# Second attention of a two-layer kernel: norm and transposes by halves inside the first feed-forward, values started in its tail, value bias added behind the division

## What was changed

The first eight tiles' rows are normalised and transposed in the up rounds of the feed-forward's second pass, ScalarE copying the transposes out. The values' weights are loaded before that pass, in two halves. Behind the last down matmul TensorE goes at once to the values: 16 groups (8 tiles by two halves of the columns), then the late eight transposes with eight groups between, then the projections and bounds in their old order with the last eight groups between the first of them. ScalarE, not VectorE, copies the values out, without the bias; it also does the norm of the second pass between them. Statistics and sums of the second pass alternate, the sum two tiles behind; the roots are taken tile by tile. The loop that alternates them is shared with the second feed-forward. The biases are loaded straight into columns, and the value bias is added to the attention's result by one more VectorE operation behind the multiplication by the reciprocal. `lnT1` is split by halves of the tokens, and buffers are placed anew for it.

```diff
-    g = k.s["g_p"]
+    if b == 0:
+        e.wait_ge(k.s["v_q1"], 64)
+        for h in range(2):
+            e.dma_start(out=k.vwT[h][:].rearrange("p (k m) -> p k m", m=512),
+                        in_=k.h["vwt"][:, h * 512:(h + 1) * 512].rearrange("(k p) m -> p k m", p=128)
+                        ).then_inc(k.s["w_v"], 16)
     for p in range(2):
         if b == 1:
             ff_rms_root(e, k, p)
-        for x, tt in enumerate(TILES):
-            n = (b * 2 + p) * 8 + x
...
-            e.tensor_scalar(k.nm[:, tt:tt + 1], mean, k.rs[:, tt:tt + 1], -1.0, ALU.mult,
-                            ALU.mult).then_inc(k.s["g_n"], 1)
+        for x in range(10 if b == 0 and p else 8):
+            if x < 8:
+                ff_root(e, k, b, p, x)
+            if b == 0 and p and x >= 2:
+                l1_root(e, k, 8 + x - 2)
+        if b == 0 and p == 0:
+            for n in range(8):
+                l1_root(e, k, n)
+def ff_root(e, k, b, p, x):
+    g, tt = k.s["g_p"], TILES[x]
+    n = (b * 2 + p) * 8 + x
+    e.wait_ge(k.s["v_ag"], n + 1)
...
+    e.tensor_scalar(k.nm[:, tt:tt + 1], mean, k.rs[:, tt:tt + 1], -1.0, ALU.mult,
+                    ALU.mult).then_inc(k.s["g_n"], 1)
...
                 mm.then_inc(k.s["t_up"], 1)
             if p == 0 and 3 <= hg < 11:
                 post_transpose(e, k, b, 5 + hg)
+            if b == 0 and p and 5 <= hg < 13:
+                l1_transpose(e, k, hg - 5)
         for oh in range(2):
             ff_down(e, k, b, f, p, oh)
...
         elif tt in (4, 5):
             if p:
                 e.wait_ge(*ff_taken(k, b, p - 1, 1, tt))
+                if b == 0:
+                    e.wait_ge(k.s["a_t1"], 8)
...
-        for x in range(8):
-            ff_half_stats(e, k, b, f, p, 1, x)
...
+        for x in range(8 + 2 * p):
+            if x < 8:
+                ff_half_stats(e, k, b, f, p, 1, x)
+            if p and x >= 2:
+                ff_add(e, k, b, f, 1, x - 2)
...
                 ff_normalise(e, k, b, f, 0, hc - 1)
+            if b == 0 and p and 10 <= hc < 26 and hc % 2 == 0:
+                l1_row(e, k, (hc - 10) // 2)
+            if b == 0 and p and 13 <= hc < 29 and hc % 2:
+                l1_turned(e, k, (hc - 13) // 2)
...
-    for x in range(8):
-        ff_normalise(e, k, b, f, 1, x)
+    if b == 1:
+        for x in range(8):
+            ff_normalise(e, k, b, f, 1, x)
...
+def l1_tile(n):
+    return n // 8 * 8 + TILES[n % 8]
+def l1_root(e, k, n):
+    t = l1_tile(n)
+    g, vv, rstd, nmr = k.s["g_lt"], k.small["ln1_vv"], k.small["ln1_rstd"], k.small["ln1_nmr"]
+    c = slice(t, t + 1)
+    e.wait_ge(k.s["v_mx"], n + 1)
+    e.tensor_scalar(vv[:, c], k.mvx[:, 2 * t + 1:2 * t + 2], EPS_LN, None, ALU.add).then_inc(g, 1)
+    e.wait_ge(g, 2 * n + 1)
+    e.tensor_tensor(rstd[:, c], vv[:, c], k.nhalf[:, 0:1], ALU.pow).then_inc(g, 1)
+    e.wait_ge(g, 2 * n + 2)
+    e.tensor_scalar(nmr[:, c], k.mvx[:, 2 * t:2 * t + 1], rstd[:, c], -1.0, ALU.mult,
+                    ALU.mult).then_inc(k.s["g_l1"], 1)
+def l1_row(e, k, n):
+    t = l1_tile(n)
+    e.wait_ge(k.s["g_l1"], n + 1)
+    if n >= 2:
+        e.wait_ge(k.s["t_tp"], LN_BASE["ln1"] + n - 1)
+    e.activation(k.tp_ln["ln1"][n % 2][:], k.xs[:, t * D:(t + 1) * D], AF.Identity,
+                 bias=k.small["ln1_nmr"][:, t:t + 1], scale=k.small["ln1_rstd"][:, t:t + 1]
+                 ).then_inc(k.s["a_lnx"], 1)
+def l1_transpose(e, k, n):
+    pt = k.tp_ps[n % 2]
+    e.wait_ge(k.s["a_lnx"], LN_BASE["ln1"] + n + 1)
+    if n in (0, 1, 8, 9):
+        e.wait_ge(*ff_taken(k, 0, n // 8, 1, 4 + n % 2))
+    if 2 <= n < 10:
+        e.wait_ge(k.s["a_t1"], n - 1)
+    elif n >= 10:
+        e.wait_ge(k.s["v_tp"], TP_BASE["ln1"] + n - 9)
+    for c in range(NCH):
+        m = e.transpose(pt[:, c * 128:(c + 1) * 128],
+                        k.tp_ln["ln1"][n % 2][:, c * 128:(c + 1) * 128], k.identB[:])
+    m.then_inc(k.s["t_tp"], 1)
+def l1_columns(k, n):
+    t = l1_tile(n)
+    return k.lnT1[t // 8][:].rearrange("p (c k) -> p c k", k=1024)[:, :, (t % 8) * 128:(t % 8 + 1) * 128]
+def l1_turned(e, k, n):
+    e.wait_ge(k.s["t_tp"], LN_BASE["ln1"] + n + 1)
+    if n == 0:
+        e.wait_ge(k.s["v_add"], 16)
+    e.activation(l1_columns(k, n), k.tp_ps[n % 2].rearrange("p (c k) -> p c k", k=128),
+                 AF.Identity).then_inc(k.s["a_t1"], 1)
+V_GROUPS = ([(h, n) for h in range(2) for n in range(8)] + [(h, n) for h in range(2) for n in range(8, 16)])
+def l1_value_place(kc):
+    return kc if kc < 7 else 15 if kc == 7 else kc - 1
+def l1_value(k, kc, lo, n):
+    at = l1_value_place(kc) * D + lo
+    return k.v1[:, at:at + n]
 def l1_sync(e, k):
-    e.wait_ge(k.s["v_mx"], NT)
-    e.wait_ge(k.s["a_n"], NT)
...
+    for dst, src in ((k.qb8, "qb"), (k.kbp, "kb"), (k.vb8, "vb")):
+        e.dma_start(out=dst[:], in_=k.h[src].rearrange("(c p) -> p c", p=128),
+                    allow_slow_non_contiguous=True).then_inc(k.s["l1b_ld"], 16)
+    e.wait_ge(k.s["t_tp"], LN_BASE["ln1"] + NT)
     for i in range(128):
         if i >= 2:
...
 def l1_gpsimd(e, k):
-    e.wait_ge(k.s["v_mx"], NT)
-    e.wait_ge(k.s["a_n"], NT)
...
+    e.wait_ge(k.s["t_dn"], 92)
...
 def l1_tensor(e, k):
-    for n, raw in enumerate((k.qb_r, k.kb_r)):
-        e.wait_ge(k.s["v_l1"], 1 + n)
...
+    def values(g):
+        h, n = V_GROUPS[g]
+        kc = l1_tile(n)
+        if g < 4:
+            e.wait_ge(*ff_taken(k, 0, 1, 1, g))
+        else:
+            e.wait_ge(k.s["a_lv"], g - 3)
+        if n >= 8 and h == 0:
+            e.wait_ge(k.s["v_tp"], TP_BASE["ln1"] + n - 7)
+        for dc in range(NCH):
+            mm = e.matmul(k.psA[:, (g % 4) * 512:(g % 4 + 1) * 512],
+                          k.lnT1[kc // 8][:, dc * 1024 + (kc % 8) * 128:dc * 1024 + (kc % 8 + 1) * 128],
+                          k.vwT[h][:, dc * 512:(dc + 1) * 512], start=(dc == 0), stop=(dc == 7))
+        mm.then_inc(k.s["t_lv"], 1)
...
-    for u in ORDER[:5]:
-        for dc in range(NCH):
...
+    e.wait_ge(k.s["w_v"], 32)
+    for g in range(16):
+        values(g)
+    for x in range(9):
+        if x < 8:
+            l1_transpose(e, k, 8 + x)
+        if x:
+            values(15 + x)
+    for x, u in enumerate(ORDER):
+        if u >= 8:
+            bound(0, u)
+        else:
+            if x == 0:
+                e.wait_ge(*ff_taken(k, 0, 1, 1, 6))
+                e.wait_ge(*ff_taken(k, 0, 1, 1, 7))
+            for dc in range(NCH):
+                project(0, u, dc)
+        if x < 8:
+            values(24 + x)
+    e.wait_ge(k.s["a_lv"], 32)
...
 def l1_vector(e, k):
-    v = k.s["v_l1"]
     e.wait_ge(k.s["l1b_ld"], 48)
-    e.tensor_scalar(k.qb_r[:], k.qb_r[:], 0.125, None, ALU.mult).then_inc(v, 1)
-    e.wait_ge(k.s["t_l1"], 1)
...
+    e.tensor_scalar(k.qb8[:], k.qb8[:], 0.125, None, ALU.mult).then_inc(k.s["v_qb"], 1)
+    for n in range(8, NT):
+        e.wait_ge(k.s["t_tp"], LN_BASE["ln1"] + n + 1)
+        e.tensor_copy(l1_columns(k, n), k.tp_ps[n % 2].rearrange("p (c k) -> p c k", k=128)
+                      ).then_inc(k.s["v_tp"], 1)
+    e.wait_ge(k.s["v_qb"], 1)
...
-    for u in ORDER[:5]:
-        project(0, u)
...
+    for u in ORDER:
+        if u >= 8:
+            largest(0, u - 8)
+        else:
+            project(0, u)
+        if u < 2:
+            square(0, u)
+        elif 8 <= u < 14:
+            square(0, u - 6)
...
             e.reciprocal(k.rden[:, c:c + 128], k.acc1[:, 512 + c:640 + c]).then_inc(k.s["v_rc"], 1)
+        elif part == 5:
+            e.wait_ge(k.s["v_rc"], 4 * g + 4)
+            e.tensor_tensor(k.acc1[:, 0:512], k.acc1[:, 0:512], k.rden[:], ALU.mult).then_inc(k.s["v_nr"], 1)
         else:
-            e.wait_ge(k.s["v_rc"], 4 * g + 4)
-            e.tensor_tensor(k.attn1[:, j * S + b * 512: j * S + (b + 1) * 512], k.acc1[:, 0:512], k.rden[:],
...
+            e.wait_ge(k.s["v_nr"], g + 1)
+            e.tensor_scalar(k.attn1[:, j * S + b * 512: j * S + (b + 1) * 512], k.acc1[:, 0:512],
+                            k.vb8[:, j:j + 1], None, ALU.add).then_inc(k.s["v_at"], 1)
     def piece(i):
         e.wait_ge(k.s[f"al{i % 2}"], 16 * (i // 2 + 1))
...
-                todo += [(g, part) for part in range(1, 6)]
+                todo += [(g, part) for part in range(1, 7)]
...
-    for part in range(1, 6):
+    for part in range(1, 7):
         norm(31, part)
 def l1_scalar(e, k):
-    e.wait_ge(k.s["g_l1"], 4)
-    act_ln_apply(e, k, "ln1", k.small["ln1_rstd"], k.small["ln1_nmr"])
...
+    def value(g):
+        h, n = V_GROUPS[g]
+        e.wait_ge(k.s["t_lv"], g + 1)
+        if g == 16:
+            e.wait_ge(k.s["v_add"], 32)
+        e.activation(l1_value(k, l1_tile(n), h * 512, 512), k.psA[:, (g % 4) * 512:(g % 4 + 1) * 512],
+                     AF.Identity).then_inc(k.s["a_lv"], 1)
+    for x in range(8):
+        ff_normalise(e, k, 0, k.ffn[0], 1, x)
+        value(2 * x)
+        value(2 * x + 1)
+        if x >= 6:
+            l1_row(e, k, 8 + x - 6)
```

(124 more changed lines are left out.)

19 lines of the change are left out of this document (removed).

## The computation

```python
    x = x + _layernorm(_L0_ffn_ref(_layernorm(x, axis=-1), ...), axis=-1)
    # second attention: 16 heads of 64, no mask in effect
    query = _layernorm(x, axis=-1)
    q = _split_heads(query @ q_w.T + q_b, h) / scale
    k = _split_heads(query @ k_w.T + k_b, h)
    v = _split_heads(query @ v_w.T + v_b, h)
    scores = jnp.einsum('bhqd,bhkd->bhqk', q, k)
    attn = jax.nn.softmax(scores.astype(jnp.float32), axis=-1).astype(query.dtype)
    ctx = jnp.einsum('bhqk,bhkd->bhqd', attn, v)
    ctx = ctx.transpose(0, 2, 1, 3).reshape(b, s, d)
    out = ctx @ out_w.T + out_b
    x = x + _layernorm(out, axis=-1)
```

## Baseline

| | |
|---|---|
| time, median of 3 | 2504.19 us (2501.24 to 2613.36) |
| the profiled execution: its time, span of its slowest core | 2500.2 us, 2498.6 us |
| busy share of the span | PE 87%, DVE 53%, ACT 54%, POOL 13% |

### Its profile

One profiled execution on the slowest core, in us unless ns is written; L12 is line 12 of the kernel. 1 busy time (PEld: TensorE's weight loads), 2 busy tenths in 40 slices (PEclk: granted clock), 3 DMA queues, 4 the chain that ended last, 5 costly groups with the idle time before them and its releaser, 6 DMA issues.

```text
span 2498.6 us, 37926 instructions; the slowest of 8 cores (2490.2 to 2498.6 us)
## 1 busy us (share of the span) xinstructions
PE 2182.1 (87%) x12075; PEld 849.6 (34%) x12075; DVE 1329.5 (53%) x2164; ACT 1345.3 (54%) x1347; POOL 328.0 (13%) x613
## 2 busy tenths in 40 slices
PE   2678888888799996998499999999988789999994
PEld 1322222222344442443243333333323344444442
DVE  2467676677675235311544665655656677445213
ACT  1247667775466323301308999999986466007402
POOL 2100000001432120000100000000002652121002
PEclk9799999999899999999599999999999999999997
DMA  8120000023066641221301222221250066742223
GB/s 183 30 53 20 16 20 22 16 57 127 18 211 227 214 141 42 77 76 43 51 9 47 64 70 67 66 67 56 71 133 18 28 201 202 239 133 76 81 72 152
DMA packets 134024, 218.41 MB, mean 87 GB/s; under 512 B 28757, under 2 KB 64389, under 8 KB 133834
## 3 DMA queue, kind: packets, MB, share of 16 engines
q1 hardware_dynamic: 98314, 168.27, 22.0%
q0 software_dynamic: 35520, 47.72, 7.9%
HBM read 180.56 MB, written 41.94 MB: 89 GB/s over the span
## 4 chain that ended last, share of the span: by engine, by line
PE 67%; DVE 11%; issue 7%; ACT 7%; POOL 4%; DMA 2%; DVEq 0%; ACTq 0%; POOLq 0%; SPq 0%
PE psA L1085 10%; PE psB L1117 9%; PE psA L1117 9%; PE psB L1492 5%; PE psA L1542 5%; PE psB L1085 4%; PE psB L1554 4%; PE psA L720 4%; PE psB L1558 4%; ACT pbuf L904 3%; PE psB L739 2%; PE psA L1517 2%; DMA w_krsb<-w_krs 2%; PE psB L743 2%; PE psA L709 2%
## 5 line engine op out<-in xcount | busy, mean ns | idle before, releaser
L1746 ACT ACTIVATE pbuf<-psA,negb 128x1024 bf16<-128x1024 f32 x512 | 549.5, 1119 | 122.2 <-PE psA L1542 120.5
L904 ACT ACTIVATE pbuf<-psA,nb 128x1024 bf16<-128x1024 f32 (+1 forms) x320 | 300.9, 985 | 114.5 <-PE psA L720 112.2
L1085 PE MATMUL psA<-xT,wb 128*128 128x512 bf16 x1408 | 321.9, 387 | 32.2 <-DVE hscr L1259 16.8
L1117 PE MATMUL psA<-wb,hbuf 128*128 128x512 bf16 x1024 | 267.1, 381 | 1.1 <-DVE s_ss L1283 1.1
L1117 PE MATMUL psB<-wb,hbuf 128*128 128x512 bf16 x1024 | 266.5, 381 | 0.0
L1554 PE MATMUL psB<-pbuf,v_km 128*64 128x512 bf16 x1024 | 201.4, 387 | 8.5 <-DVE acc L1658 4.1
L1085 PEld LDWEIGHTS psA<-xT,wb 128*128 128x128 bf16 x1408 | 138.8, 99 | 205.7 <-issue 50.0
L1542 PE MATMUL psA<-qpair,kpair 64*128 64x512 bf16 x1024 | 200.8, 387 | 8.4 <-ACT pbuf L1746 3.1
L1558 PE MATMUL psB<-pbuf,ones 128*64 128x512 bf16 x1024 | 198.9, 382 | 0.0
L830 DVE TENSOR_SCALAR pbuf<-pbuf 128x1024 bf16<-128x1024 bf16 (+1 forms) x320 | 118.7, 372 | 109.8 <-ACT pbuf L904 109.6
L720 PE MATMUL psA<-qA,kA 96*128 96x512 bf16 (+1 forms) x320 | 118.1, 369 | 42.6 <-DVE kA L812 20.0
(11 more groups left out here) (221 smaller groups left out, 2931.6 us busy)
## 6 DMA issues: line engine op xcount, KB each, us to landing
wq_scr<-wb POOLq DMA_DIRECT2D x128, 256.0 KB, 4.5
wb<-wq_scr SPq DMA_DIRECT2D x128, 256.0 KB, 2.6
wraw<-w1t SPq DMA_DIRECT2D x32, 512.0 KB, 4.5
wraw<-w2t SPq DMA_DIRECT2D x32, 512.0 KB, 5.0
al_wf<-wupt SPq DMA_DIRECT2D x64, 256.0 KB, 2.8
al_wf<-wdnt SPq DMA_DIRECT2D x64, 256.0 KB, 2.6
wraw<-wupt SPq DMA_DIRECT2D x32, 512.0 KB, 4.5
wraw<-wdnt SPq DMA_DIRECT2D x32, 512.0 KB, 5.0
```

The costliest lines, as they stand in the source:

```text
L904: e.activation(k.pbuf[it.e % NP0][:].rearrange("p (h c) -> p h c", c=512)[:, :, it.off:512], slot.rearrange("p (h c) -> p h c", c=512)[:, ...
L1085: mm = e.matmul(ff_pair(k, hc)[:, th * 512:(th + 1) * 512], f.wb[(p * 64 + 2 * hg + c // 4) % NW][:, (c % 4) * 256 + hx * 128:(c % 4) * 25 ...
L1117: return e.matmul(ff_bank(k, tt), f.hbuf[:, hc * 1024 + tt * 128:hc * 1024 + (tt + 1) * 128], w[:, (hc % 2) * 512:(hc % 2 + 1) * 512], sta ...
L1746: e.activation(k.pbuf1[n % NP1][:], k.psA[:, (n % 2) * 1024:(n % 2 + 1) * 1024], AF.Exp, scale=1.0, bias=k.negb[j % 2][:]).then_inc(k.s["a ...
```

## Expected

A chain leaving TensorE mostly idle was taken to bound the kernel around the change. The first exponential 49 us earlier, less 4 to 8 us in the second pass, leaves about 44 of 2504 us: 2460 us, between 2447 and 2473.

## Measured

The edit saved 1.0% of the run time.

| | before | after |
|---|---|---|
| time, median | 2502.86 us | 2477.77 us |
| ratio of the times | | 0.9899, 95% interval 0.9879 to 0.9918 |
| span of the profiled execution's slowest core | 2498.6 us | 2478.6 us |
| busy share of the span: PE, DVE, ACT, POOL | 87, 53, 54, 13% | 87, 53, 55, 14% |

What follows compares the result with a forecast made beforehand.

Steps and rivals of the forecast that it cites:

- The tail: From feed-forward to first exponential of the attention: exponential starts near 1269.5 instead of 1318.9, 49 us earlier.
- Its last sum: End of the stretch before the first exponential: 1260.5, plus 6.5 us alternation and bias, plus 2 us slow clock.
- sixteen value groups: Behind the feed-forward's last matmul: sixteen half-values on TensorE, 28.5 us, from about 1176.5 to 1205.
- about 6 us of waiting: After the sixteen half-values: TensorE waits to 1211 for late transposes' copies by VectorE, still held by 31 us of sums.
- a short dip of the clock: Behind TensorE's wait for VectorE's copies, before the projections: a slow clock costs 2 us.
- The feared case: After TensorE's wait: clock falls to 0.50 and stays, 50 us of matmuls take 100, time 2510 us; slower: 0.03.
- the early transposes and their rows: In the feed-forward's second pass: early transposes and short waits for their rows push it back by 4 to 8 us.
- nothing of the attention changes but its last addition: In the attention: the extra VectorE addition (0.69 us) is hidden while ScalarE bounds; only the last one shows.
- the units at the end: Before the first exponential: last units alternate between TensorE and VectorE, the exponential's bias comes last, 6.5 us.
- the addition behind the division: In the attention: extra VectorE operation of 0.69 us, hidden because ScalarE bounds; only the last one shows.

## Afterwards

### Why the prediction was wrong

The forecast was 2460 us, a gain of 44; the kernel took 2477.77 and gained 25. The main cause of what was measured: starting the value matmuls behind the last down matmul, under VectorE's sums, is worth 31.8 us, the slower clock of an idle TensorE included (with the values put behind the transposes again, the stretch from the last relu of the first feed-forward to the first exponential of the second attention grew from 203.7 to 235.5 us and the time went back to 1.0017 of the kernel before). The whole change takes 51.5 us out of that stretch, and 22 us are given back before and behind it, where the prediction had allowed 4 to 8.

- *The tail was sized rightly.* The prediction moved the first exponential 49 us closer to the feed-forward's end; measured 51.5. (Its last sum, 1260.5 + 6.5 + 2, is 1269.0 and not 1269.5, which changes nothing.) Its parts held too: sixteen value groups in 28.5 us (27.79), about 6 us of waiting behind them (3.33 + 2.34, though the 3.33 were for a row that ScalarE wrote late and not for VectorE's copy), a short dip of the clock. The feared case, the clock staying at half for all that follows, did not come: it was granted 0.83 in the window of the waits and 1.00 in the next.
- *The step that failed first: the early transposes and their rows push the second pass back by "4 to 8 us", since the waits for rows are short.* The up rounds grew by 13.5 us, from 361.7 to 375.2. The prediction took TensorE to have no idle time in the second pass, so that only its own work would count. The kernel before shows otherwise: TensorE stood seven times, 18.6 to 21.9 us in all by core, for VectorE, which made the sums and statistics of the first pass and so set the pace of these rounds. Rounding and relus queued up behind them, and the first row was begun at 992.78, when the up matmuls ahead of its transpose had ended near 987.3. TensorE runs its program in order, so it stood 6.96 us in front of the first transpose and 0.83 or 0.55 us in front of the others, 11.1 us on core 4 (9.4 to 11.2 by core). With the transposes one round-group later, and the copies of their results with them, these waits were gone and the up rounds took 366.1 us, 9.1 less, of which 1.0 came back before the first exponential. The remaining 4.4 us over the kernel before are near the transposes' own time of about 0.45 us each (8 x 0.45 = 3.6).
- *The second step that failed: nothing of the attention changes but its last addition.* From first to last exponential it grew by 8.9 us, 586.7 to 595.6. Moving the last eight value groups between the last projections and bounds took 5.2 us of this away, and 3.5 us ahead of the first exponential. The prediction saw that the units at the end alternate with VectorE and put the bias last, but not that the same move takes the cover from a load: the second pair's weights can be fetched only when the first pair's last projection has read them, and TensorE met them 6.52 us before they had landed (4.4 to 6.5 by core). Before, value matmuls stood between.
- *The same step, second part: the addition behind the division was held to be hidden, because it is on VectorE while ScalarE bounds the attention.* Leaving it out shortened the attention by 3.3 us in one execution. The waits carry this: seven times, once per pair of heads, TensorE waits for a maximum that VectorE makes behind the addition, 5.9 us in all with it and 2.8 without it, the same on all eight cores, and ScalarE's next score comes later by as much (1.18 us of waiting in place of 0.79). VectorE is busy for only 61% of the attention (341.88 of 560 us between 1300 and 1860), but at the turn of the pairs its queue stands in front of the engine that feeds ScalarE.
- *Not shown to be due to the change:* the first relu came 3.5 us later than before, although the two programs do the same work up to there (the load of the values' weights starts at 905 us). In the other kernels with the change its median lay between 698.5 and 701.2 us, so most of this is scatter between executions; all six lie above the 697.7 of before, so a small part may be real, and its cause stays open. The shared loop that alternates statistics and sums did not show in the second feed-forward either: last exponential to the end took 593.9 us before and 592.5 after.

With the transposes later, the value groups moved and the addition left out (so not the whole computation) the kernel took 2456.05 us, 0.9796 of the kernel before: near the predicted time, but by another kernel than the one predicted.

On the load: the two fetches of 256 KB, issued 0.9 us apart, landed after 5.1 and 7.3 us. The kernel before had loads no faster (medians of 4.5 to 4.8 and 6.0 to 7.8 us on three cores); it had work in front of them. The Trainium skill's page "DMA: Bandwidth & Descriptors", section "Anatomy of one DMA — SWDGE (gpsimd) path", gives a fixed 2.0 us and 436 KB for each further us; an estimate by it for 256 KB is 2.6 us each. The trace is two to three times slower, with most packets between 1265 and 1300 us under 512 B (2128 of 2514); why was not tested, and the measurement decides.

### What to carry to other kernels

When work is hoisted into another engine's busy stretch, first look which engine sets the pace there, then place it behind its producer by the depth of the queue between the two engines, not by program order: an engine that runs its program in order and stands in front of an operand loses its own work too, and one slot later these waits were gone. Before moving filler work away, list what it covers: here the matmuls that were moved had hidden a weight reload, a VectorE-TensorE alternation and a small bias chain. And compare kernels by stretches between the same instructions on all cores: 9 us of 2500 was lost in the scatter of the times, and plain there, where the cores of a kernel agreed within 2 us.

### What the runs showed of the hardware

- Behind the wait of 6.96 us TensorE worked for a while at the lower of its two clock levels, 1.2 GHz (0.50): up matmuls took as much as 634 ns, beside a median of 379. Windows of that stretch (core 4; us of each: PE, PEld, DVE, ACT, POOL busy, clock, DMA share, GB/s):

```profile
996.00:998.00 2.00, 2.00 (x6) 0.67 (x5) 0.00 (x0) 0.00 (x0) 0.00 (x0) 0.50 0.00 0
998.00:1000.00 2.00, 2.00 (x11) 0.89 (x10) 0.00 (x0) 0.00 (x0) 0.00 (x0) 1.00 0.00 0
```

  It is hardly a loss of the change. The kernel before shows the same at that place behind a wait of 3.38 us (core 6), and 32 up matmuls took 8.75 us there, 8.54 with the change:

```profile
994.00:996.00 2.00, 2.00 (x6) 0.76 (x5) 0.00 (x0) 1.06 (x1) 0.00 (x0) 0.53 0.00 0
996.00:998.00 2.00, 2.00 (x11) 0.89 (x10) 0.96 (x1) 0.00 (x0) 0.00 (x0) 1.00 0.00 0
```

  The 6.52 us wait for weights ended at 0.50 too, and the clock stayed there until 1287; the first projections behind it took a median of 634 ns. The Trainium skill's page "TensorE: Matmul & The Clock Gate", section "HAM oscillation — how this bites in real kernels", tells of waits for DMA that send the clock back to its lower level; the wait for weights agrees, and the rows above show it for waits on ScalarE and VectorE.
- An engine that is busy for 61% of a stretch can still hold up another there: one more VectorE operation of 0.5 us per 16 score tiles cost 3.1 us of waiting over seven pairs of heads, at the turn of each pair.
- The addition of a column to 128 x 512 float32 in SBUF with a bfloat16 result took VectorE 505 ns, the multiplication of two such float32 tiles 686 ns.
